# Graph attention on one core: edge units started in the h stage, weights built inside the first block, s rows in pieces, last halves interleaved

### What is the reference?

```python
hn = relu(layernorm(x))
h = (hn @ W).reshape(n, heads, head_dim)
src = einsum('nhd,d->nh', h, a[:head_dim, 0]); dst = einsum('nhd,d->nh', h, a[head_dim:, 0])
e = src[:, :, None] + dst.T[None, :, :]
e = where(e > 0, e, 0.2 * e)
attn = softmax(where(adj[:, None, :] > 0, e, -9e15), axis=-1)
out = einsum('nhm,mhd->nhd', attn, h).reshape(n, 128)
return x + (layernorm(out) * gamma + beta)
```

### What does the change do?

Five edge units are loaded, made and turned during the h stage. The exponentials move to a buffer of their own (`feat`), since the turned edges lie where they were. The sum over h on TensorE is issued ahead of the branch. Of the 16 groups of weights, two are built ahead of the main stage; the other 14 are built in the first 56 steps, through two buffers in the residual's space. The s rows of the next block are loaded as four DMAs of one head each, at edge units 22, 24, 26 and 28, instead of one at unit 8. The residual is loaded at unit 1 of the next block instead of at unit 30. In the last block the second half has buffers of its own, and the stages of the halves are issued in the order shown.

```diff
 # sync engine
+            for u in range(NADJ):
+                load(u)
+            for u in range(AHEAD_U):
+                sp.wait_ge(edges_made, u + 1)
+                load(u + NADJ)
+                turn(u)
+
             sp.wait_ge(s_copied, 1)
             sp.dma_start(sd_dram...).then_inc(sd_stored, 16)
             sp.wait_ge(sd_stored, 16)
...
-                rows(0)
-                for u in range(NADJ):
-                    load(u)
-                for u in range(UNITS):
+                for h in range(H):
+                    rows(0, h)
+                for u in range(AHEAD_U, UNITS):
                     b, ub = divmod(u, UB)
                     sp.wait_ge(edges_made, u + 1)
                     if u + NADJ < UNITS:
                         load(u + NADJ)
                     turn(u)
-                    if ub == 8:
-                        if b + 1 < BLOCKS:
+                    if b + 1 < BLOCKS and ub in (22, 24, 26, 28):
+                        if ub == 22:
                             sp.wait_ge(hsum_copied, 1)
+                            sp.wait_ge(scaled, 2 * WSTEPS // 2)
                             sp.wait_ge(masks_made, b * NT + 1)
-                            rows(b + 1)
+                        rows(b + 1, (ub - 22) // 2)
+                    if ub == 1 and b > 0:
+                        residual(b - 1)
...
 # vector engine
+            early = {PSTEPS - 3: [0], PSTEPS - 2: [1], PSTEPS - 1: [2], PSTEPS: [3, 4]}
             for st in range(PSTEPS + LAG):
...
+                for u in early.get(st, []):
+                    edges(u)
...
-                with dve.Fori(0, WSTEPS // 2) as g2:
...
+                for g in range(FIRST_G):
+                    scale(g, xw[2 * g:2 * g + 2])
+                for g in range(FIRST_G):
+                    low(g, xw[2 * g:2 * g + 2])
...
-                for u in range(AHEAD_U):
-                    edges(u)
                 signs(0)
                 for t in range(STEPS):
                     b, k = divmod(t, NT)
+                    g = t // WG + FIRST_G
+                    if g < WSTEPS and t % WG == 0:
+                        dve.wait_ge(lo_made, 2 * g)
+                        scale(g, xl)
                     if t + 1 < STEPS:
                         signs(t + 1)
                     if t % 2 == 0 and t // 2 + AHEAD_U < UNITS:
                         edges(t // 2 + AHEAD_U)
                     masks(t)
+                    if g < WSTEPS and t % WG == WG - 1:
+                        low(g, xl)
+                    if t == STEPS - 2:
+                        add_beta(b)
...
-                add_beta(BLOCKS - 1)
-                for q in range(2):
-                    for stage in range(10):
+                for q, stages in ((0, range(7)), (1, range(7)), (0, range(8, 10)), (1, range(8, 10))):
+                    for stage in stages:
                         finish_rows(BLOCKS - 1, q, stage)
 # scalar engine
                 for t in range(STEPS):
                     signs(t)
+                    g = t // WG + FIRST_G
+                    if g < WSTEPS and t % WG == 2:
+                        high(g, xl)
 # tensor engine
+            pe.wait_ge(ones_made, 1)
+            for t in range(NT):
+                last = nc.tensor.matmul(bank[6][:, 0:H * HA], ones[:, :], hbig[:, t * H * HA:(t + 1) * H * HA], ...)
+            last.then_inc(hsum_made, 1)
             takes = fast(pe)
...
+                    if b == 0 and k % WG == 0:
+                        pe.wait_ge(lo_made, 2 * (k // WG + 1))
                     pe.wait_ge(masks_made, t + 1)
```

More of the change, by code:

```diff
@@ L80, in bass_gat_preln_kernel @@
     FLUSH_K = 3
+    FIRST_G = 2
     GIB = 4
@@ L157, in bass_gat_preln_kernel @@
         part16 = split[:, 2].bitcast(bf16)[:, 0:H * HA]
-        ex = edge_cols[:, 0].bitcast(fp32).rearrange("p u i -> p (u i)")
+        feat_f = sb("feat", [P, IB // 2 * F], fp32)
+        x_res_f = sb("x_res", [P, 2 * XN], fp32)
+        xl = [x_res_f[:, k * XN:(k + 1) * XN].rearrange("p (t h c) -> p t h c", h=H, c=HA) for k in range(2)]
+        ex = feat_f[:, :]
         expU = ex[:, 0:NT * H].rearrange("p (t h) -> p t h", h=H)
@@ L175, in ln_buffers @@
             }
-        x_res = sb("x_res", [P, IB, F], fp32)[:, :, :]
-        feat = sb("feat", [P, IB // 2, F], fp32)[:, :, :]
+        x_res = x_res_f[:, 0:IB * F].rearrange("p (i f) -> p i f", f=F)
         s_second = hbig[:, 0:H * BI].rearrange("p (h i) -> p h i", i=BI)
@@ L190, in bass_gat_preln_kernel, with row_buffers @@
         sums = after(IB * (4 * H - 1) * HA).rearrange("p (i m) -> p i m", i=IB)
[L191 to L195, removed]
+        def row_buffers(get, feat):
+            return {
+                "feat": feat.rearrange("p (i f) -> p i f", f=F),
+                "st": get(6 * HB).rearrange("p (i c) -> p i c", c=6),
+                "mv": get(2 * HB).rearrange("p (i c) -> p i c", c=2),
+                "rstd": get(HB),
+                "var": get(HB),
+                "e0": get(HB * H).rearrange("p (i h) -> p i h", h=H),
+            }
+        rows_buf = row_buffers(after, feat_f[:, :])
+        place = [HB * F]
+        rows_last = row_buffers(take, zf[:, 0:HB * F])
         logits = wf[:, 0:N]
@@ L282, in bass_gat_preln_kernel @@
         acc_copied = sem("acc_copied")
-        rows_step = sem("rows_step")
+        rows_step = [sem(f"rows_step{q}") for q in range(2)]
+        beta_added = sem("beta_added")
         var_made = sem("var_made")
@@ L362, in _ @@
             sp.dma_start(bet[:, :], beta.partition_broadcast(P)).then_inc(consts_loaded, 16)
-            sp.wait_ge(s_copied, 1)
-            sp.dma_start(sd_dram.rearrange("(k h) (t p) -> (h t) k p", p=P, k=4), sd_st).then_inc(sd_stored, 16)
-            sp.wait_ge(sd_stored, 16)
             adj_v = adj.rearrange("(b g p r) (n j) -> b n g p r j", g=GR, r=2, p=P, j=GJ * P)
[L368 to L371, removed]
             def load(u):
@@ L383, in turn, with rows, residual @@
                 sp.dma_start_transpose(cols16[:, group % 2, :, g * P:(g + 1) * P], rows16[:, u % NROW]).then_inc(edges_turned[u % NROW], 16)
-            def rows(b):
-                sp.dma_start(s_rows[b % 2], sd_dram[0:H, b * BI:(b + 1) * BI].partition_broadcast(P)).then_inc(rows_loaded[b % 2], 16)
+            for u in range(NADJ):
[4 more added lines that the diff above has]
+                turn(u)
+            sp.wait_ge(s_copied, 1)
+            sp.dma_start(sd_dram.rearrange("(k h) (t p) -> (h t) k p", p=P, k=4), sd_st).then_inc(sd_stored, 16)
+            sp.wait_ge(sd_stored, 16)
+            adj_t = adj.rearrange("(t p) j -> t p j", p=P)
+            xr_v = x.rearrange("(b i p) f -> b p i f", i=IB, p=P)
+            xg_v = x.rearrange("(b i p) f -> b p i f", i=GIB, p=P)
+            out_v = out.rearrange("(b q i p) f -> b q p i f", i=HB, q=2, p=P)
+            def rows(b, h):
+                sp.dma_start(s_rows[b % 2][:, h], sd_dram[h, b * BI:(b + 1) * BI].partition_broadcast(P)).then_inc(rows_loaded[b % 2], 16)
+            def residual(b):
+                if b == 0:
+                    sp.wait_ge(lo_made, 2 * WSTEPS)
+                else:
+                    sp.wait_ge(y_stored, 2 * 16 * b)
+                sp.dma_start(x_res, xr_v[b]).then_inc(x_res_loaded, 16)
             def store(b, q):
@@ L404, in fast_loads @@
                     turn(u)
-                    if ub == 8:
-                        if b + 1 < BLOCKS:
+                    if b + 1 < BLOCKS and ub in (22, 24, 26, 28):
+                        if ub == 22:
                             sp.wait_ge(hsum_copied, 1)
+                            sp.wait_ge(scaled, 2 * WSTEPS // 2)
                             sp.wait_ge(masks_made, b * NT + 1)
-                            rows(b + 1)
+                        rows(b + 1, (ub - 22) // 2)
+                    if ub == 1 and b > 0:
+                        residual(b - 1)
                     if ub == 19 and b > 0:
                         store(b - 1, 0)
-                    if ub == 28 and b > 0:
+                    if ub == 29 and b > 0:
                         store(b - 1, 1)
[L414 to L419, removed]
+                residual(BLOCKS - 1)
                 for q in range(2):
@@ L427, in general @@
                 sp.wait_ge(flag_made, 1)
+                for u in range(AHEAD_U, AHEAD_U + NADJ):
+                    sp.wait_ge(adj_loaded[u % NADJ], 16 * (u // NADJ + 1))
+                for u in range(AHEAD_U - NROW, AHEAD_U):
+                    sp.wait_ge(edges_turned[u % NROW], 16 * (u // NROW + 1))
                 with sp.Fori(0, GBLOCKS) as b:
@@ L505, in _ @@
                     for q in range(2):
-                        pool.wait_ge(rows_step, b * 19 + 1 + q * 9 + 7)
-                        nc.gpsimd.tensor_tensor(row_var, row_mv[:, :, 1], epsc[:, 0:HB], ALU.add).then_inc(var_made, 1)
+                        buf = rows_last if b == BLOCKS - 1 and q == 1 else rows_buf
```

(62 more changed lines are left out.)

### What does the profiler show before the change?

The page is one execution under the profiler, slowest core; times in us unless marked ns, Lnnn a source line. Parts: engine busy times, 40 slices in busy tenths (PEclk is TensorE's granted clock), DMA queues, the critical chain, the costliest instruction groups (busy, mean ns, idle before and its releaser), DMA issues. The chain is left out here.

```text
span 1717.0 us, 55837 instructions
## 1 busy us (share of the span) xinstructions
PE 1585.0 (92%) x25159; PEld 1508.7 (88%) x25159; DVE 1587.7 (92%) x2132; ACT 1445.6 (84%) x1476; POOL 83.7 (5%) x81
## 2 busy tenths in 40 slices
PE   6716999999999999999999899999999899999995
PEld 5716899998999899998999899998999899999994
DVE  5687899999999899999999899999999899999996
ACT  4556799888899789997989889998899789898892
POOL 4000000001000000000000000000000000000000
PEclk9867999999999999999999999999999999999998
DMA  4228988999898989999999988999899988988850
GB/s 103 61 77 262 275 215 226 229 259 233 222 236 222 265 209 226 238 256 217 228 237 237 256 203 228 250 242 245 209 245 243 242 200 231 261 209 222 213 151 14
DMA packets 370863, 369.00 MB, mean 215 GB/s; under 512 B 275520, under 2 KB 300992, under 8 KB 370624
## 3 DMA queue, kind: packets, MB, share of 16 engines
q1 hardware_dynamic: 369584, 364.89, 83.4%
q10 hardware_dynamic: 1040, 0.52, 0.1%
HBM read 293.80 MB, written 4.46 MB: 174 GB/s over the span
## 5 line engine op out<-in xcount | busy, mean ns | idle before, releaser
L971 PE MATMUL psum<-weights,maskB 128*128 128x132 f16 (+1 forms) x16384 | 1505.6, 219 | 0.0
L971 PEld LDWEIGHTS psum<-weights,maskB 128*128 128x128 fp8e4 x16384 | 1279.4, 96 | 69.4
L967 PE MATMUL psum<-weights,edge_cols 128*128 128x264 f16 x4096 | 1121.4, 274 | 32.5 <-DVE maskB L727 32.2
L853 ACT ACTIVATE below<-s_first,steep 128x1024 fp8e4<-128x1024 f32 x640 | 678.4, 1140 | 98.3 <-DVE maskB L727 94.7
L853 ACT ACTIVATE below<-hbig,steep 128x1024 fp8e4<-128x1024 f32 x640 | 677.8, 1141 | 74.6 <-DVE maskB L727 71.3
L972 PE MATMUL psum<-weights,maskB 128*128 128x33 f16 x4096 | 739.0, 180 | 0.0
L727 DVE TENSOR_TENSOR maskB<-below,edge_cols 128x2048 uint16<-128x2048 uint16 x512 | 620.7, 1212 | 57.3 <-issue 32.0
L967 PEld LDWEIGHTS psum<-weights,edge_cols 128*128 128x128 fp8e4 x4096 | 401.7, 98 | 37.1 <-DVE maskB L727 35.8
L972 PEld LDWEIGHTS psum<-weights,maskB 128*128 128x128 fp8e4 x4096 | 398.7, 97 | 0.0
L704 DVE TENSOR_SCALAR region<-region 128x2048 uint8<-128x2048 f32 x256 | 312.1, 1220 | 19.9 <-DMA region<-in_adj_dram 19.8
L713 DVE TENSOR_SCALAR below<-s_first,negd 128x1024 uint8<-128x1024 f32 x384 | 273.9, 740 | 0.0
(11 more groups left out here) (84 smaller groups left out, 351.7 us busy)
## 6 DMA issues: line engine op xcount, KB each, us to landing
region<-in_adj_dram SPq DMA_DIRECT2D x256, 1024.0 KB, 7.8
s_first<-sd_scratch SPq DMA_DIRECT2D x4, 2048.0 KB, 10.8
hbig<-sd_scratch SPq DMA_DIRECT2D x4, 2048.0 KB, 10.4
edge_cols<-region SPq DMA_TRANSPOSE x256, 7.8
x_res<-in_x_dram SPq DMA_DIRECT2D x8, 512.0 KB, 7.1
out_dram<-x_res SPq DMA_DIRECT2D x16, 256.0 KB, 3.7
weights<-in_x_dram SPq DMA_DIRECT2D x7, 512.0 KB, 7.2
weights<-in_x_dram ACTq DMA_DIRECT2D x1, 512.0 KB, 4.4
```

The source lines that it names most:

```text
L853: last = nc.scalar.activation(below[:, t % DEEP, h], s_rows[b % 2][:, h], ACT.Sigmoid, bias=steep[:, k:k + 1, h], scale=-STEEP, saturate=F ...
L967: nc.tensor.matmul(acc_u[it][:, ::2], edge_cols[:, group % 2, j, cols], weights_all[:, k, ::2], start=False, stop=False, skip_group_check= ...
L971: nc.tensor.matmul(acc[it][:, h::H], mB, w[:, h:4 * H - 1:H], start=False, stop=False, skip_group_check=True)
```

### What were the times without the change?

| what | us |
|---|---|
| median of three runs | 1718.66 |
| time of the profiled execution | 1718.72 |
| its span | 1717.0 |
| PE busy | 1585.0 (92%) |
| DVE busy | 1587.7 (92%) |
| ACT busy | 1445.6 (84%) |
| DMA queue of the loads, share of 16 engines | 83.4% |
| DMA of the s rows (2 MB), issue to landing, median | 10.8 |

### Did it help?

| | before | after |
|---|---|---|
| median, us | 1717.9 (1716.12 to 1720.61, 4 runs) | 1659.7 (1657.08 to 1661.42, 4 runs) |
| profiled execution, us | 1718.72 | 1657.08 |
| its span, us | 1717.0 | 1655.3 |

What follows compares the result with a forecast made beforehand. TensorE's idle front bounded the start, VectorE would pace the first block, and turned edges held later blocks. Front 26 us net, s rows 11 and end 3 sum to 40 us: 1679 us, range 1660 to 1697.

Steps and rivals of the forecast that it cites:

- the front: Stage ahead of the main stage: its earlier start, less what the first block gives back, worth 26 us net.
- The start of the main stage: TensorE's start, at 144.7 us before, comes near 96 us, 48 us earlier, with early edges and two weight groups ahead.
- What the first block gives back: First block: 14 moved weight groups make VectorE set the pace, 2.90 to about 3.4 us a step, about 27 us lost.
- stalls that it already had: First block: some 5 us of transfer stalls disappear in the slower steps.
- The s rows: Later blocks: four smaller loads, where VectorE no longer finishes rows, remove perhaps a third of waits on turned edges, 11 us.
- The end: Interleaved end of the last block takes out two GpSimd waits of 1.4 us: 3 us.
- The other side: First block: TensorE gets the half clock for a third of its steps, adding 50 us: 1729 us; slower given 0.03.

Runs made afterwards that it cites:

- after, weights ahead: The changed kernel with all 16 weight groups built ahead of the main stage, in the order of the kernel before; 1674.37 us, ratio to before 0.9734.
- after, edges late: The changed kernel with the first five edge units loaded, made and turned after the s rows are asked for; 1676.36 us, ratio to before 0.9745.

### Why was the prediction wrong?

The kernel went from 1717.9 to 1659.7 us, 58 us, where 40 were forecast. The main cause of the gain is the front: from the end of the h stage to the first product of the main stage 47 us went, and the first block gave 18 back, 29 net. The cause of the miss is the load of the s rows, 2 MB for each block of 64 steps: cut into four pieces it was worth 22 us in blocks 1 to 6, where 11 were forecast. Another 7.6 us of the profiled pair, some 4 by the medians, lie in the h stage and are nearly all chance.

- **The start of the main stage.** Forecast near 96 us, 48 earlier, by making edges in idle time and building only two weight groups ahead. The first product started at 89.8 us; 7.6 us of that are the shorter h stage. Measured from the last maximum over h to the first product, the time fell from 75.4 to 28.1 us, 47.3. Right. Both parts are needed: with all weights built ahead of the main stage again the time between is 54.7 us (the kernel took 1674.37), with the first five edge units after the s rows again it is 43.6 (1676.36). What ends it is what was named: the sum over h, for which VectorE waits until 76.8 us, the s rows, for which it waits until 83.8, and some VectorE work.
- **What the first block gives back.** Forecast 27 us, less 5 of stalls that it already had, so 22; measured 17.9. A step was put at 3.4 us, where it had been 2.90, and is 3.33, with VectorE 39.90 of 40 us busy; over 56 steps that is 24 us, not 27. (The forecast's own operands, 2.81 and 0.64 us, make 3.45 and 31 us.) With all weights ahead the block is back at 191.5 us, so these weights are all of it. Right in kind, 4 us too dear.
- **The s rows.** This is the step that failed. The forecast took TensorE's 28.6 us of waits in the later blocks, gave four smaller loads "perhaps a third" of them, 11 us (a third is 9.5), and leaned in part on their place, where VectorE no longer finishes rows. Measured: blocks 1 to 6 went from 1168.7 to 1146.3 us, and the kernel before with only the s rows in four pieces, at the new place, went to 1691.86 us, ratio 0.985. The place (edge unit 8 before, 22 to 28 after) does little or nothing: in the changed kernel one 2 MB DMA at unit 22 took 1687.45 us, one at unit 8 1683.05, four pieces at units 8 to 14 1667.02. Cutting the load does it. From the second block on, the first transposing DMA behind 2 MB held the sync engine's queue for 6.7 to 9.4 us, that behind a piece of 0.5 MB for 5.8 at most; where it was followed through it was 8.12 us against 1.54, and behind the 8.12 the masks of a later step waited 3.70 us for turned edges.
- **Why the waits were too small a base.** From block 1 to block 6 TensorE's waits for masks fell from 28.1 to 11.8 us, over half of them and not a third: 16 of the 22.4 us. The other 6 are more than waits: a long wait of TensorE is not all that a stall costs. In the changed kernel with one 2 MB DMA at unit 8 it came back after 3.95 us without work at the half clock (1.2 for 2.4 GHz), for nine tiles at 0.67 us instead of 0.37, 2.8 us more. Before the change four of blocks 1 to 6 had a mean granted clock of 0.98 or 0.99, each 194.6 to 197.0 us long, against 193.3 and 193.4 of the two at 1.00; after it all six have 1.00. The forecast counted waits alone and left this out.
- **The h stage.** Nothing was forecast for it. Its last maximum came 7.6 us earlier in the profiled execution of after (61.69 against 69.34 us). In eight kernels it lies between 61.7 and 69.3 us and does not follow the kernel: with edges made in the h stage, as after, it came at 61.7, 67.4, 67.5, 68.5 and 69.3 us, without them at 65.1, 65.2 and 69.3. It follows when TensorE was granted the full clock: from 21.9 us on to beyond the last maximum in this execution of after, from 38.2 to 65.5 us in that of before. That is chance as far as these eight single executions show, and belongs to no term; the times of one kernel spread over 3 to 10 us as well.
- **The end.** Forecast 3 us for two waits on GpSimd of 1.4 us; block 7 and the end lost 2.3 us, and neither wait is left.
- **The other side.** The half clock in a first block where TensorE is idle an eighth of each step, 1729 us, did not come: the granted clock reads 1.00 in all stretches of the first block from 100 us on. Its waits there, 1.6 us at the longest, did not lower it; those of 3.36 to 4.62 us in the later blocks of the kernel before did. The Trainium skill, TensorE: Matmul & The Clock Gate, Part 1, has the clock gated by how busy the array has been recently; the trace agrees in both places.

The range failed as well, by 0.3 us. It had room for each term alone, but three terms erred on one side: 11 us in the later blocks, 4 in the first, and some 4 in the h stage by the medians. Without the last, which is luck, the time would lie just inside the range, and the s rows would still be worth twice their term.

What stays open: why a transposing DMA holds the queue that long behind a 2 MB load is not shown, only that it does. The four pieces are smaller and also two edge units apart; four pieces issued in a row were not tried, so that size here stands for both. Whether loads issued from another engine would do as well was not tried either. With four pieces at units 8 to 14 blocks 1 to 6 took 1149.7 us, which lies within the 1145.7 to 1150.7 of the four kernels with them at units 22 to 28, so no worth of the place is shown.

### What carries over to other kernels?

Where small transfers with a deadline share a queue with a big one without, cut the big one and spread the pieces; here this was worth 1.5% by itself (1691.86 us, ratio 0.985), and one big load at the new place kept none of it. A long stall of TensorE can cost more than the wait, by the matmuls behind it at the half clock; the mean clock of the stage shows whether they are there. Work taken out of a serial front is worth its length less what it adds to the engine that sets the pace of the loop: here 26.6 us for 19.0, so 7.6 net.

### What did the runs show of the hardware?

TensorE's matmuls in the h stage come at two rates, and when the faster one sets in differs between executions. In the kernel before, a pair of matmuls for h still takes 0.77 us at 31.44 us, and 0.50 at 38.16:

```profile
31.44 0.77 PE L905 MATMUL psum<-below 128*128 128x128 f32 x2
...
38.16 0.50 PE L905 MATMUL psum<-below 128*128 128x128 f32 x2
```

In the kernel after, such a pair takes 0.47 us from 21.95 us on:

```profile
21.14 0.77 PE L959 MATMUL psum<-below 128*128 128x128 f32 x2
...
21.95 0.47 PE L959 MATMUL psum<-below 128*128 128x128 f32 x2
```

|---|---|---|---|---|
| before | 38.2 | 65.5 | 6.2 | 69.3 |
| after | 21.9 | 79.9 | 5.1 | 61.7 |
| after, rows one DMA at 8 | 30.1 | 60.8 | 7.6 | 67.5 |
| after, rows one DMA at 22 | 38.5 | 65.8 | 6.1 | 69.3 |
| after, rows four DMAs at 8 to 14 | 31.0 | 61.7 | 7.1 | 67.4 |
| before, rows four DMAs at 22 to 28 | 22.2 | 56.3 | 8.4 | 65.1 |
| after, weights ahead | 38.9 | 86.7 | 5.1 | 68.5 |
| after, edges late | 22.2 | 56.4 | 8.4 | 65.2 |

The Trainium skill, TensorE: Matmul & The Clock Gate, Part 1, says that the number of slow matmuls at a kernel's start is run-variable, as it depends on the phase of the clock gate; the traces agree that it varies, by up to 17 us.

Issuing a DMA is not always short. The Trainium skill, DMA: Bandwidth & Descriptors, Issuing engines are not separate DMA queues, calls the time on the sequencer usually small relative to the DMA itself. The trace does not bear this out for a transposing DMA behind a 2 MB load: with one DMA at unit 8 the transposing DMAs took 1.23 us to issue at the least and 9.41 at the most, where they land 7.7 us after they are issued at the median and the 2 MB load in 10.7.
